# Gated block: first columns in four pieces, gate tables in PSUM, another order around batch 1

**Profile.** The page is one execution under the profiler, slowest core; times in us unless marked ns, Lnnn a source line. Parts: engine busy times, 40 slices in busy tenths (PEclk is TensorE's granted clock), DMA queues, the critical chain, the costliest instruction groups (busy, mean ns, idle before and its releaser), DMA issues.

```text
span 382.2 us, 6331 instructions
## 1 busy us (share of the span) xinstructions
PE 368.0 (96%) x2164; PEld 349.2 (91%) x2164; DVE 253.8 (66%) x701; ACT 169.0 (44%) x283; POOL 187.8 (49%) x119
## 2 busy tenths in 40 slices
PE   7998999687999999999999999999999999999996
PEld 7866889686999999999999999999899999998996
DVE  1388986996587865876678765876778765463601
ACT  1376766134654348244563347342572342043030
POOL 0065999458432694038541785137640682032511
PEclk9999999798999999999999999999999999999999
DMA  7999902046403164040812146030821210001102
GB/s 236 390 401 384 375 10 110 2 164 191 190 6 111 56 192 192 3 161 22 305 57 94 70 133 251 0 126 39 280 104 55 110 55 3 0 3 55 57 0 110
DMA packets 16704, 48.76 MB, mean 128 GB/s; under 512 B 2097, under 2 KB 6321, under 8 KB 16689
## 3 DMA queue, kind: packets, MB, share of 16 engines
q1 hardware_dynamic: 15952, 48.28, 34.9%
q10 hardware_dynamic: 736, 0.30, 0.3%
HBM read 40.18 MB, written 8.39 MB: 127 GB/s over the span
## 4 chain that ended last, share of the span: by engine, by line
PE 80%; POOL 9%; issue 3%; DVE 3%; DMA 2%; ACT 1%; SPq 0%; DVEq 0%; POOLq 0%
PE bank L1103 58%; PE bank L1113 8%; PE bank L1219 5%; POOL w_ext_lo L500 3%; PE bank L1133 3%; PE bank L1189 3%; DMA xd_first<-in_x_cols 2%; PE bank L1150 2%; POOL resid L488 1%; POOL cd_lo L471 1%; POOL b_up_lo L524 1%; PE bank L1159 1%; DVE xt_lo L913 1%; POOL x_rstd L460 1%; DVE x_stats L784 1%
## 5 line engine op out<-in xcount | busy, mean ns | idle before, releaser
L1103 PE MATMUL bank<-w_ext_hi,xt_hi 128*128 128x384 f32 (+1 forms) x384 | 133.2, 347 | 0.7 <-DVE xt_lo L913 0.7
L1103 PE MATMUL bank<-w_ext_lo,xt_hi 128*128 128x384 f32 (+1 forms) x384 | 130.4, 340 | 0.0
L1103 PE MATMUL bank<-w_ext_hi,xt_lo 128*128 128x384 f32 (+1 forms) x384 | 130.3, 339 | 0.0
L1103 PEld LDWEIGHTS bank<-w_ext_hi,xt_hi 128*128 128x128 f32 x384 | 73.5, 191 | 1.7 <-DVE xt_lo L913 0.9
L1103 PEld LDWEIGHTS bank<-w_ext_hi,xt_lo 128*128 128x128 f32 x384 | 73.1, 190 | 0.5 <-issue 0.2
L1103 PEld LDWEIGHTS bank<-w_ext_lo,xt_hi 128*128 128x128 f32 x384 | 72.9, 190 | 0.0
L494 POOL TENSOR_TENSOR fin<-fin,resid 128x1024 f32<-128x1024 f32 x15 | 35.9, 2393 | 20.8 <-ACT fin L637 20.8
L637 ACT ACTIVATE fin<-bank,fin_shift,fin_scale 128x384 f32<-128x384 f32 (+1 forms) x45 | 25.2, 630 | 33.8 <-PE bank L1219 29.3
L471 POOL TENSOR_TENSOR cd_lo<-cd_raw,cd_hi 128x1024 fp32r<-128x1024 f32 x12 | 28.5, 2395 | 22.3 <-ACT cd_hi L581 22.3
L488 POOL TENSOR_TENSOR resid<-x,tf_bias 128x1024 f32<-128x1024 f32 x16 | 38.0, 2395 | 0.5
L611 ACT ACTIVATE y<-x,x_neg_mean 128x1024 f32<-128x1024 f32 x16 | 18.4, 1152 | 38.1 <-DVE x_var L906 38.1
(11 more groups left out here) (136 smaller groups left out, 699.4 us busy)
## 6 DMA issues: line engine op xcount, KB each, us to landing
out<-fin SPq DMA_DIRECT2D x15, 512.0 KB, 2.6
cd_raw<-in_ctx_cols SPq DMA_DIRECT2D x14, 512.0 KB, 6.9
xd_raw<-in_x_cols SPq DMA_DIRECT2D x14, 512.0 KB, 7.7
cs_raw<-in_ctx SPq DMA_DIRECT2D x14, 512.0 KB, 4.7
x_w<-in_x SPq DMA_DIRECT2D x14, 512.0 KB, 3.2
w_ext_raw<-in_w_ext_t SPq DMA_DIRECT2D x4, 768.0 KB, 14.3
w_ext_raw<-in_w_ext_t SPq DMA_DIRECT2D x2, 784.0 KB, 12.0
cd_first<-in_ctx_cols SPq DMA_DIRECT2D x2, 512.0 KB, 6.7
```

Source lines behind the costliest of these rows:

```text
L1103: last = nc.tensor.matmul(dst, w_at(weights[a], k), m_at(moving[c], k), start=(k == 0 and (a, c) == PARTS[0]), stop=(k == steps - 1 and (a ...
```

**Old kernel.**

| what | before |
|---|---|
| time, median of 3 (lowest to highest) | 382.98 us (382.49 to 384.23) |
| the profiled execution: its time / its span | 384.04 us / 382.2 us |
| mean granted TensorE clock | 0.986 |
| busy: TensorE matmul / VectorE / GpSimd / ScalarE | 368.0 / 253.8 / 187.8 / 169.0 us |
| first matmul on x's columns of batch 0 (start) | 9.18 us |
| columns of batch 0: issue of xd_first to landing, in the chain that ended last | 7.85 us |
| hc of tile 1 of batch 0 asked for by TensorE / there | 68.8 / 71.8 us |
| first matmul of y_chunk of batch 2 (start) | 91.72 us |

**Computes.**

```python
def reference(x, ctx, g_xattn, g_ffn, Wt, Wp, Wg, Wz, gn_w, gn_b, W_base, b_base, W_router, A_stack, B_stack):
    # attention-like block; q = LN(x), k = v = ctx; 8 groups of 32 rows
    t = einsum('oc,bcd->bod', Wt, ctx)
    p = einsum('oc,bcd->bod', Wp, LN(x))
    g = einsum('oc,bcd->bod', Wg, ctx)
    att = sum(p * g, over each group's rows and d)
    y = einsum('goi,bgid->bgod', Wz per group, att * t)
    yn = (y - mean of group) * rsqrt(var of group + 1e-5)
    x = x + tanh(g_xattn) * (yn * gn_w + gn_b + ctx)
    # low-rank experts, 8 of rank 16, the best 2 of each row
    xf = LN(x)
    probs = softmax(xf @ W_router.T)
    combine = top-2 of probs, divided by their sum
    h = einsum('nd,erd->ner', xf, A_stack) * combine
    ffn = xf @ W_base.T + b_base + einsum('ner,eor->no', h, B_stack) * 2.0
    return x + tanh(g_ffn) * ffn
```

**Change tried.** The first columns of x and ctx come in four pieces instead of two, from DRAM tensors in which each quarter is contiguous; TensorE starts the Gram matrices of batch 0 quarter by quarter, after half as many warming matmuls, and makes the combined weight behind them instead of between them. Two small loads move from ScalarE's queue to SyncE's, and the columns of batch 1 are issued between the two halves of the first weight chunk. The gate's tables (a copy of the logits, differences, ranks, top) lie in unused columns of the PSUM banks of the first chunk. The order of several pieces of work around batch 1 differs: w_p's low part on GpSimd, exps and the columns of ctx on ScalarE, hct_low(0, 1) and the sums of batch 2 on VectorE, y of batch 1 and the transposes on TensorE.

```diff
--- before.py
+++ after.py
@@ -29,7 +29,7 @@
 TOP_K = 2
 
 TINY = 1.2e-38
-WARM = 18
+WARM = 9
 
 
 def gated_block_kernel(nc, x, ctx, x_cols, ctx_cols, g_both, wt, wp_t, wg, wz_t, gn_cols,
@@ -53,6 +53,8 @@
     NQ = 2 * T
     QB = KD // 2
     KH = KD // 2
+    QUARTERS = 4
+    KQ = KD // QUARTERS
     PARTS = ((0, 0), (1, 0), (0, 1))
     assert T == 2 and HALVES == 2 and CG == 32 and ER == P and KD == 8
 
@@ -164,10 +166,6 @@
         logit = sb("logit", [P, T, E])
         neg_max = sb("neg_max", [P, T])
         prob = sb("prob", [P, T, E])
-        diff = sb("diff", [P, T, E, E])
-        beats = diff
-        rank = sb("rank", [P, T, E])
-        top = sb("top", [P, T, E])
         top_sum = sb("top_sum", [P, T])
         top_inv = sb("top_inv", [P, T])
         combine = sb("combine", [P, T, E])
@@ -175,6 +173,12 @@
         bank = [stack.enter_context(nc.psum_tensor(f"bank{n}", [P, NF], F32)) for n in range(8)]
         tr_bank = [bank[0], bank[1]]
         first_bank = [bank[2], bank[3]]
+        gate_at = [0, E, E + E * E, 2 * E + E * E, 3 * E + E * E]
+        gate_cols = [[first_bank[t][:, WIDTH[0] + lo:WIDTH[0] + hi] for lo, hi in zip(gate_at, gate_at[1:])]
+                     for t in range(T)]
+        assert WIDTH[0] + gate_at[-1] <= NF
+        logit_ps, diff, rank, top = [[gate_cols[t][k] for t in range(T)] for k in range(4)]
+        diff = [d.rearrange("p (e f) -> p e f", e=E) for d in diff]
         y_bank = [bank[6], bank[7], bank[5], bank[4]]
         rest_bank = [[bank[4], bank[5]], [bank[6], bank[7]]]
         gn_ps = bank[0][:, 16:16 + 6 * T].rearrange("p (k t) -> p k t", t=T)
@@ -211,8 +215,8 @@
 
         x_first_loaded = [sem(f"x_first{t}_loaded") for t in range(T)]
         ctx_first_loaded = [sem(f"ctx_first{t}_loaded") for t in range(T)]
-        xd_first_loaded = [sem(f"xd_first{h}_loaded") for h in range(2)]
-        cd_first_loaded = [sem(f"cd_first{h}_loaded") for h in range(2)]
+        xd_first_loaded = [sem(f"xd_first{q}_loaded") for q in range(QUARTERS)]
+        cd_first_loaded = [sem(f"cd_first{q}_loaded") for q in range(QUARTERS)]
         x_loaded = [sem(f"x{t}_loaded") for t in range(T)]
         ctx_loaded = [sem(f"ctx{t}_loaded") for t in range(T)]
         xd_loaded = [sem(f"xd{h}_loaded") for h in range(2)]
@@ -330,17 +334,11 @@
 
         def wait_xd(engine, b, h):
 
-            if is_batch(b, 0):
-                engine.wait_ge(xd_first_loaded[h], 16)
-            else:
-                engine.wait_ge(xd_loaded[h], count(16, b - 1, 16))
+            engine.wait_ge(xd_loaded[h], count(16, b - 1, 16))
 
         def wait_cd(engine, b, h):
 
-            if is_batch(b, 0):
-                engine.wait_ge(cd_first_loaded[h], 16)
-            else:
-                engine.wait_ge(cd_loaded[h], count(16, b - 1, 16))
+            engine.wait_ge(cd_loaded[h], count(16, b - 1, 16))
 
         def s_bank(b, t):
 
@@ -387,12 +385,19 @@
                     sp.wait_ge(c_sum_ready, 2 * T)
                 sp.dma_start(cs_raw[:, t, :], ctx_v[b][:, t, :]).then_inc(ctx_loaded[t], 16)
 
+            def half_of(cols, b, h):
+
+                return cols[b][2 * h:2 * h + 2].rearrange("q p k c -> p q (k c)")
+
+            def quarters(tile, h):
+                return tile[:, kh(h), :].rearrange("p (q k) c -> p q (k c)", q=2)
+
             def load_cols(b):
                 if not is_batch(b, 1):
                     sp.wait_ge(s_done, count(T, b, 0))
                 for h in range(2):
-                    sp.dma_start(cd_raw[:, kh(h), :], ctx_cols[b][:, kh(h), :]).then_inc(cd_loaded[h], 16)
-                    sp.dma_start(xd_raw[:, kh(h), :], x_cols[b][:, kh(h), :]).then_inc(xd_loaded[h], 16)
+                    sp.dma_start(quarters(cd_raw, h), half_of(ctx_cols, b, h)).then_inc(cd_loaded[h], 16)
+                    sp.dma_start(quarters(xd_raw, h), half_of(x_cols, b, h)).then_inc(xd_loaded[h], 16)
 
             def store(b, t):
                 sp.wait_ge(added, credited(T, b, t + 1))
@@ -403,19 +408,23 @@
                 src = w_ext_t[k * P:(k + KH) * P, lo:hi].rearrange("(k p) n -> p k n", p=P)
                 sp.dma_start(w_ext_raw[n][:, kh(h), :], src).then_inc(chunk_loaded[n][h], 16)
 
-            for h in range(2):
-                sp.dma_start(cd_first[:, kh(h), :], ctx_cols[0][:, kh(h), :]).then_inc(cd_first_loaded[h], 16)
-                sp.dma_start(xd_first[:, kh(h), :], x_cols[0][:, kh(h), :]).then_inc(xd_first_loaded[h], 16)
+            for q in range(QUARTERS):
+                ks = slice(q * KQ, (q + 1) * KQ)
+                sp.dma_start(cd_first[:, ks, :], ctx_cols[0][q]).then_inc(cd_first_loaded[q], 16)
+                sp.dma_start(xd_first[:, ks, :], x_cols[0][q]).then_inc(xd_first_loaded[q], 16)
+                if q == 1:
+                    sp.dma_start(wt_raw[:, :, :], wt.rearrange("(t p) c -> p t c", p=P)).then_inc(wt_loaded, 16)
             for t in range(T):
                 sp.dma_start(ctx_first[:, t, :], ctx_v[0][:, t, :]).then_inc(ctx_first_loaded[t], 16)
+            sp.dma_start(gates[:, :], g_both.partition_broadcast(P)).then_inc(small_loaded, 16)
             for t in range(T):
                 sp.dma_start(x_first[:, t, :], x_v[0][:, t, :]).then_inc(x_first_loaded[t], 16)
             sp.dma_start(w_p_raw[:, :, :], wp_t.rearrange("(t p) c -> p t c", p=P)).then_inc(wp_loaded, 16)
             sp.dma_start(w_g[:, :, :], wg.rearrange("(t p) c -> p t c", p=P)).then_inc(wg_loaded, 16)
             sp.dma_start(gn_wb[:, :, :], gn_cols).then_inc(gn_loaded, 16)
-            for h in range(2):
-                load_half(0, h)
+            load_half(0, 0)
             load_cols(1)
+            load_half(0, 1)
             for t in range(T):
                 load_ctx(1, t)
             for h in range(2):
@@ -516,10 +525,6 @@
             half_low(1, 1)
             half_low(2, 0)
             half_low(2, 1)
-            pool.wait_ge(wp_hi, 1)
-            pool.wait_ge(v_done, EARLY * T)
-            nc.gpsimd.tensor_tensor(w_p[1][:, :, :], w_p_raw[:, :, :], w_p[0][:, :, :].bitcast(F32),
-                                    ALU.subtract).then_inc(wp_ready, 1)
             pool.wait_ge(up_hi, 1)
             nc.gpsimd.tensor_tensor(b_up[1][:, :], b_up_raw[:, :], b_up[0][:, :].bitcast(F32), ALU.subtract)\
                 .then_inc(up_split, 1)
@@ -527,13 +532,10 @@
 
             def step(i, prepare):
                 residual(i - 1)
-                if is_batch(i, 1):
-                    rstd_group(i)
                 if prepare:
                     cd_low(i + 1, 0)
                     cd_low(i + 1, 1)
-                if not is_batch(i, 1):
-                    rstd_group(i)
+                rstd_group(i)
                 rstd_x1(i)
                 add(i - 1, 0)
                 if prepare:
@@ -542,7 +544,20 @@
                     ctx_low(i + 1, 1)
                 add(i - 1, 1)
 
-            step(1, True)
+            residual(0)
+            rstd_group(1)
+            cd_low(2, 0)
+            cd_low(2, 1)
+            pool.wait_ge(wp_hi, 1)
+            pool.wait_ge(v_done, EARLY * T)
+            nc.gpsimd.tensor_tensor(w_p[1][:, :, :], w_p_raw[:, :, :], w_p[0][:, :, :].bitcast(F32),
+                                    ALU.subtract).then_inc(wp_ready, 1)
+            add(0, 0)
+            rstd_x(2)
+            ctx_low(2, 0)
+            ctx_low(2, 1)
+            rstd_x1(1)
+            add(0, 1)
             with pool.Fori(2, NB - 1) as i:
                 step(i, True)
             step(NB - 1, False)
@@ -654,13 +669,11 @@
             act.sem_inc(banks_read, CREDIT)
             for free in (hct_lo_ready, added, stored):
                 act.sem_inc(free, 1)
-            act.dma_start(wt_raw[:, :, :], wt.rearrange("(t p) c -> p t c", p=P)).then_inc(wt_loaded, 16)
             act.wait_ge(wz_cleared, 1)
             for q in range(P // CG):
                 rows = slice(q * CG, (q + 1) * CG)
                 src = wz_t.rearrange("(t q) i o -> q i t o", t=T)[q]
                 act.dma_start(wz_diag[rows, :, rows], src).then_inc(wz_loaded, 16)
-            act.dma_start(gates[:, :], g_both.partition_broadcast(P)).then_inc(small_loaded, 16)
             act.wait_ge(m_done, 1)
             nc.scalar.activation(w_m_full[:, :, :], bank[0][:, :].rearrange("p (t c) -> p t c", t=T), ACT.Copy)\
                 .then_inc(wm_copied, 1)
@@ -752,14 +765,14 @@
 
             operands(2)
             hct_high(0, 0)
+            exps(0, 1)
             context(2)
-            exps(0, 1)
             finish(0, 0)
             hct_high(0, 1)
+            for t in range(T):
+                ctx_column(2, t)
             x1_center(1, 0)
             x1_center(1, 1)
-            for t in range(T):
-                ctx_column(2, t)
             finish(0, 1)
             with act.Fori(2, NB - 1) as i:
                 step(i, True)
@@ -925,22 +938,23 @@
                     ins.then_inc(gate_chain, 1)
```

(58 more changed lines are left out.)

**Predicted.** TensorE is nearly always busy from batch 2 on, so gains must come from the 92 us before y_chunk(2, 0), where the wait for cs_lo then sets it. 4.7 + 1 + 1 = 6.7 us off gives 376.3 us, range 372.5 to 380.5.

**After the run.** New time over old: 0.9906, so faster.

| | before | changed kernel |
|---|---|---|
| time, median (lowest to highest) | 383.61 us (382.49 to 384.27) | 379.62 us (378.96 to 379.7) |
| ratio to before, 95% interval | 1 | 0.9906 (0.988 to 0.9933) |
| span of the profiled execution | 382.2 us | 377.8 us |
| mean granted TensorE clock | 0.986 | 0.991 |
| first operation of new_residual(1) starts | 74.17 us | 68.39 us |

A fourth execution of the changed kernel, at 387.18 us, was disturbed and is left out of the ratio and of the range in the table.

A forecast was written before the change was run, and what follows sets the result against it.

The forecast's parts named there:

- small VectorE operations held up by GpSimd: Gate of tile 1, batch 0: operations took 2.32 and 2.06 us beside GpSimd; tables in PSUM would bring hc near 62 us.
- TensorE's own waits: Before y of batch 2: 3.0 us for hc, the slow clock behind it and 1.6 us for hct_lo go, 7.6 us together.
- the earlier transpose: hct_low(0, 1) waits for the transpose near 68.8 us, so new_residual(1) starts near 69.5 instead of 74.2, 4.7 us earlier.
- the earlier first product: Kernel start: quarters let TensorE begin some 4 us before 9.18; with w_p's low part moved on GpSimd, 1 us carried.
- Sum: 4.7 + 1 + 1: Whole kernel: earlier new_residual(1), the start, and summing each tile behind its own statistics take 6.7 us off, giving 376.3 us.
- 1 us more off the statistics: From x1's variance to cs_lo, 11.3 us: summing each tile behind its own statistics saves about 1 us.
- a slow clock after it much as before: TensorE arrives near 82 us, waits some 4 us for cs_lo, then runs at a slow clock about as before.
- The way to slower: Quarter gaps and the longer cs_lo wait hold clock at 0.50; chunk 0's later half delays ScalarE, GpSimd: 386 us; slower 0.06.

**Why the prediction had the direction and not the size.**

The forecast was 376.3 us from 382.98, 1.7% off, with a range of 372.5 to 380.5; measured was a ratio of 0.9906, 0.9% off, and 379.62 us. In what follows y stands for the first twelve products of the attention part of batch 2 on TensorE, cs_lo the low part of its ctx, which GpSimd makes and y waits for, hc the gated activations of a tile of batch 0, hct_lo the low part of their transpose, and the stage of x1 the two sums and statistics of batch 1's new residual on VectorE.

- **The main cause of the gain was named rightly: small VectorE operations held up by GpSimd.** In the kernel before, the gate of tile 1 of batch 0 works on 64 and 8 elements a row in SBUF while GpSimd runs 1024-element operations; its compare took 2.32 us, its combine 2.06 us, and with the tables in PSUM they take 0.23 us each. With the tables alone moved to PSUM the kernel took 379.17 us, ratio 0.9909; with everything changed but the tables it took 383.59 us, ratio 1.0025. So the tables in PSUM are the gain, all of it. The Trainium skill, page SBUF — State Buffer, section Who interferes with whom, says that a VectorE instruction with two SBUF inputs contends with a GpSimd instruction that reads SBUF, and that one with at most one SBUF input, outside certain modes, does not. The trace agrees: the compare with one input in PSUM no longer waits, 0.23 against 2.32 us, though GpSimd's b_up_lo runs beside it (57.52 to 59.94 us).

- **TensorE's own waits went as forecast.** The 3.0 us for hc, the stretch of some 6 us at half clock behind it and the 1.6 us for hct_lo are gone. It was also right that this would not reach the end as such, because the chain through x1, the statistics of batch 2 and cs_lo sets when y can begin: TensorE's wait for cs_lo grew from 2.3 to 6.3 us.

- **The start of x1's stage came out as forecast, in part by luck.** The forecast took 4.7 us for the earlier transpose and 1 us for the earlier first product and GpSimd, 5.7 us together; it moved from 74.17 to 68.39 us, 5.78 us. But the earlier first product (5.20 instead of 9.18 us) brought only 0.26 of that 1 us: with the old start put back and the rest changed, the stage began at 68.65 us. The other part came from an order to which the forecast gave nothing: with two pieces of the same product of batch 1 ahead of the transposes of batch 0, a wait of 1.16 us of TensorE for ScalarE at 36.5 us is gone, and TensorE reached the transpose of hc at 67.50 instead of 68.8 us.

- **The step that failed: "Sum: 4.7 + 1 + 1" let the stage of x1 move unchanged and counted 1 us more off the statistics behind it.** From the first sum of x1 to the second variance took 6.25 us before (74.17 to 80.42, the end of that row) and takes 7.50 us now (68.39 to 75.89). Moved earlier, the stage runs into GpSimd's work: the first sum takes 2.33 us instead of 1.28, the second 1.48 instead of 1.28. That gives back 1.25 us. From the second variance to y the gain was 0.43 us (11.44 to 11.01, start to start), not 1: with each tile summed behind its own statistics, the second tile's variance comes 4.46 us behind x1's instead of 3.44, and the run from there to y is shorter by 1.45 us (8.00 to 6.55), since cs_lo of the second tile no longer waits for its sum. So y begins 5.78 - 1.25 + 0.43 = 4.96 us earlier, not 6.7. That the hold sets this stage was seen again with the making of hct_lo put back behind x1's sums: the first sum started 0.85 us earlier, took 3.22 us, and the operation behind it began at 70.67 us against 70.65.

- **The second failure: "a slow clock after it much as before".** The twelve products of y behind the wait take 4.83 us, 0.47 us more than before, which leaves 4.49 us at the transposes; the span is 4.4 us shorter. More matters: the forecast took this half clock as given, and it is a cost. At full clock the same products take 2.87 us. With products whose result is thrown away in the wait, so that the clock stayed at 1.00, the kernel took 377.87 us, and the same program without them 380.37 us on the same chip.

- **Rows of one long execution.** The forecast read its waits from an execution of 384.04 us and took them off a median of 382.98 us. The traces are 4.4 us apart, the times 3.6 us.

- **Where the rest of the change went.** Besides the tables, it makes y able to begin 1.75 us earlier (86.76 against 88.51 us with the tables alone), and gives it back: with hct_lo made ahead of x1's stage, TensorE's slack gathers in a single wait of 6.3 us directly ahead of y, and y runs at half clock, 4.83 against 2.87 us. With only this one call put back behind x1's stage the kernel took 378.17 and, on another chip, 378.38 us, ratios 0.989 and 0.9891, with y's products at 2.87 us both times. The times do not show a worth of the new start of the kernel: with the old one it took 380.26 us, ratio 0.9933, an interval that overlaps the changed kernel's; the traces show 0.24 us at y.

- **The way to slower came about in one half, and small.** TensorE started at 5.20 instead of 9.18 us with the clock at 1.00, so the gaps between quarters cost no clock. But the later second half of the first weight chunk did delay GpSimd on the chain: its operation on the group variances of batch 0 (g_rstd) had its input 0.95 us earlier and started 0.22 us earlier, behind the low part of that half. This is some 0.7 us, and why so little is left of the earlier start. What the new start is worth with the load of that half in its old place was not measured.

One thing stays open. With the useless products ahead of the transposes instead of behind them, the kernel took 380.37 us, no less than the changed kernel beside it (380.35 us), though its mean clock was higher; no trace of a typical execution shows why.

**What to carry to other kernels.**

When VectorE's small operations take microseconds in a trace, look at what GpSimd does at that time and which operands lie in SBUF; a table moved to unused PSUM columns took them from 2.3 to 0.23 us here. When a change removes waits of TensorE ahead of one that stays, add up what that last wait becomes and price the matmuls directly behind it at half clock. Here 4.2 us of waiting further up, ahead of work that had time to spare, cost nothing at the end, and 6.3 us directly ahead of y cost about 2 us. A chain moved earlier meets other company: check which GpSimd operations it now runs beside before carrying its duration over. And a load put behind another one to let an early chain start can hold that chain further on: follow each piece of a new start as far as the next engine before it is credited.

**What was not expected of the hardware.**

- Holding goes from VectorE to GpSimd as well. g_rstd, two elements a row on GpSimd, took 0.70 us alone and 1.69 us beside VectorE's xd_lo; two cd_lo took 4.68 us beside the gate's small operations and 5.74 us beside the sums of x1.
- Starting an operation earlier did not end it earlier: the sum of x1 took 1.28 us beside an idle GpSimd, 2.33 us when started at 68.39 us and 3.22 us when started at 67.54 us, these two ending alike near 70.7 us. GpSimd's first cd_lo ended near 69.6 us there, 1.1 us before.
- A hold seems to last over several instructions at times. In one execution, of 388.28 us, a sum of the same size (x_w) started at 55.27 us and ended at 65.3 us, 10.03 us later; GpSimd had run subtractions and additions without a pause until 64.2 us. This was seen once, and no run isolates it.
- The half clock is paid after the wait, not in it. Behind a wait of 6.2 us twelve matmuls of 512 columns took 5.28 us, and 2.86 us when TensorE had been busy with useless products until they began.
